# Recurrent sweeps seeded from 16-bit inputs, with exact projections made later and biases added by ScalarE

## The chip, the cores and the metric

The kernel runs on all 8 cores of one Trainium2 chip. Each core works on 4 of the 32 sequences and needs nothing from the others. The metric is the device time of the slowest core, in microseconds (us). A core has a TensorE for matmuls into PSUM (8 banks of 512 f32 columns), VectorE, ScalarE and GpSimd for elementwise work, and SyncE, which issues DMAs. Each engine takes its instructions in the order in which they are written; engines wait for each other by semaphores.

## What is computed

A GRU over 128 time steps, then a small mixture of experts. The state of a step depends on the state before:

```python
Xz = jnp.einsum('btc,hc->tbh', X, Wxz) + bxz   # Xr, Xh likewise
def step(H, xs):
    xz, xr, xh = xs
    Z = jax.nn.sigmoid(xz + H @ Whz.T + bhz)
    R = jax.nn.sigmoid(xr + H @ Whr.T + bhr)
    H_tilda = jnp.tanh(xh + R * H @ Whh.T + bhh)
    H_new = Z * H + (1.0 - Z) * H_tilda
    Y = H_new @ Whq.T + bhq
    return (H_new, Y)
...
x = x + _L0_cond_ref(x, cond_1024, ...)   # the GRU
x = x + _L1_cond_ref(x, cond_1024, ...)   # shared and routed experts
```

## The kernel before

The kernel doesn't walk the 128 steps. It guesses all states, computes all gates from them at once, and gets new states from these gates by a scan along time; after enough such sweeps the states stand still. The channels (128) lie on the partitions. A row is one sequence, 128 time steps; a core has B = 4 rows and N = 512 columns, in CHUNKS = 2 halves of 256 columns. An item is one row in one sweep, numbered through: items 0 to 3 are the first sweep, which has no recurrent part, items 4 to 31 are seven rounds with 16-bit states and weights, items 32 to 59 are seven full sweeps in f32. At the end GpSimd compares the last two sweeps; if a state moved by more than 2^-16, a loop of 128 exact sweeps would follow, which doesn't run with this data.

PSUM holds for each gate (R, Z, H) and each half one bank, `gate_bank[gate][c]`. For each sweep such a bank is first seeded with the input projection of its 256 columns and then the recurrent matmul of each of its two rows adds its 128 columns. What is done for an item:

- TensorE: R and Z of the item (`gate_of_item`), after an odd item the seeds of R and Z of a half (`seeds_of_gates`), one item later the seed of H (`seed_of_cand`), then H of the item before (`cand_of_item`). Two rows of a half share a bank, so the matmul of the second row waits until ScalarE has read the first.
- ScalarE: cand of the item two before (tanh, L563), r (L557) and z (L560) of this item (sigmoid).
- VectorE: update from z and cand (L647), reset = r x state (L643), the scan (L651).

The input projections with both biases are made once, at the start: six f32 matmuls (L332) from x_sb and w_in_sb into the gate banks; ScalarE and VectorE add the bias and keep the result in SBUF in f32 (`in_full`, L538 and L808); VectorE and GpSimd round them to `in_high` for TensorE (L817, L897), and GpSimd computes for H the rest, `cand_low` (L901). A seed of a round is a matmul of an identity with `in_high` (all matmuls of these kinds stand at L292). For the full sweeps H is seeded from `in_high` and `cand_low`; R and Z are copied from `in_full` into their banks by ScalarE (`refill_r`, L571) and VectorE (`refill_z`, L839). Since the projections have their bias already, the activations of the rounds and full sweeps read no bias.

Loads: SyncE issues x (half 0), small (biases, condition), x (half 1), the identity, w_rec, and once w_rec has landed the experts' weights (L264 to L272); ScalarE issues w_in, one DMA for each gate (L527). GpSimd rounds w_rec to 16 bits (L895). Small matmuls on constants (`keep_warm`) fill TensorE's waits at the start and in the first round.

## Time and profile before

| | us |
|---|---|
| median of 3 runs | 78.88 (78.8, 78.88, 79.16) |
| the profiled execution | 78.16 |
| its span, core 0 (slowest) | 76.4 |
| spans of cores 1 to 7 | 74.7, 75.5, 75.8, 75.3, 75.3, 74.9, 75.7 |
| PE, DVE, ACT, POOL busy, core 0 | 70.3, 61.7, 53.1, 7.9 |

The span goes from the first to the last instruction of a core; 1.8 us of the profiled execution lie around it. Busy times add up the durations of instructions, and neighbours on one engine overlap, so how far apart two instructions start says more of what an engine can do than how long one lasts. In the views PE is TensorE, DVE VectorE, ACT ScalarE, POOL GpSimd, SP SyncE; a q behind an engine's name is its queue of DMA issues.

### The profile page before, as it was taken

To read this page: it belongs to the slowest core of one execution; us is meant where nothing else is said; L and a number is where in the kernel's file an instruction comes from. 1 tells how busy PE (TensorE), PEld (TensorE's weight loads), DVE (VectorE), ACT (ScalarE), POOL (GpSimd) and SP (SyncE) were. 2 spreads that over 40 slices of the span, in tenths; PEclk is the share of its full clock that TensorE was granted. 3 is DMA by queue.
4 is the path that set the end of the run, shared out by engine and by line. 5 is a ranking of instruction groups with operands and counts; after the bars stand their busy time and mean duration, and the time that the engine had idled before them with its cause. 6 is when DMAs were issued, how large, how long until landed. Compare 5 with 4: busy or idle time off the path is not lost.

```text
span 76.4 us, 1797 instructions; the slowest of 8 cores (74.7 to 76.4 us)
## 1 busy us (share of the span) xinstructions
PE 70.3 (92%) x520; PEld 59.4 (78%) x520; DVE 61.7 (81%) x257; ACT 53.1 (69%) x205; POOL 7.9 (10%) x14
## 2 busy tenths in 40 slices
PE   6799999888999998999999999999999999999940
PEld 6677777555767665999999999999989888767820
DVE  1015989989999999999999999999985599959220
ACT  0725686798999999899999999999840686170000
POOL 0002066200000000000000000000005970000000
PEclk9999999999999999999999999999999999999999
DMA  0861793000000000000000000000000000000022
GB/s 0 225 101 55 146 294 100 0 0 9 0 0 0 0 0 9 0 0 4 0 0 0 9 0 0 4 0 0 0 13 0 0 0 0 0 0 0 0 75 76
DMA packets 1631, 2.14 MB, mean 28 GB/s; under 512 B 444, under 2 KB 1492, under 8 KB 1620
## 3 DMA queue, kind: packets, MB, share of 16 engines
q1 hardware_dynamic: 1188, 1.81, 9.3%
q10 hardware_dynamic: 432, 0.20, 0.9%
q8 instruction: 5, 0.08, 0.5%
q14 instruction: 6, 0.05, 0.2%
HBM read 1.74 MB, written 0.26 MB: 26 GB/s over the span
## 4 chain that ended last, share of the span: by engine, by line
PE 66%; DVE 18%; issue 6%; DMA 4%; ACT 2%; DVEq 0%
PE bank L292 36%; PE bank L408 9%; PE bank L332 7%; DVE update L647 6%; DVE state_round L651 6%; DVE reset_round L643 5%; PE bank L468 5%; DMA w_in_sb<-w_in 4%; PE bank L462 3%; PE bank L322 1%; PE bank L413 1%; PE bank L455 1%; PE bank L424 1%; ACT in_full L538 1%; DVE out_sb L761 1%
## 5 line engine op out<-in xcount | busy, mean ns | idle before, releaser
L292 PE MATMUL bank<-state_full,w_rec_sb 128*128 128x128 f32 x112 | 19.4, 296 | 0.2 <-DVE state_full L651 0.2
L563 ACT ACTIVATE cand<-bank 128x128 f32<-128x128 f32 x56 | 15.5, 276 | 3.0 <-PE bank L292 2.3
L292 PE MATMUL bank<-in_high,ident_round 128*128 128x256 f32 x56 | 17.0, 345 | 0.2 <-DVE in_high L817 0.2
L647 DVE SCALAR_TENSOR_TENSOR update<-z_gate,cand 128x128 f32<-128x128 f32 x60 | 16.9, 281 | 0.1
L292 PEld LDWEIGHTS bank<-state_full,w_rec_sb 128*128 128x128 f32 x112 | 15.1, 189 | 0.8 <-ACT bank L571 0.3
L560 ACT ACTIVATE z_gate<-bank 128x128 f32<-128x128 f32 x56 | 15.6, 279 | 0.0
L651 DVE TENSOR_TENSOR_SCAN state_round<-z_gate,update 128x129 f16<-128x129 f32 x28 | 11.9, 427 | 0.0
L651 DVE TENSOR_TENSOR_SCAN state_full<-z_gate,update 128x129 f32<-128x129 f32 x28 | 11.7, 417 | 0.0
L292 PE MATMUL bank<-reset_full,w_rec_sb 128*128 128x128 f32 x56 | 10.9, 276 | 0.0
L292 PEld LDWEIGHTS bank<-in_high,ident_round 128*128 128x128 f32 x56 | 9.6, 190 | 0.7 <-DVE in_high L817 0.3
L292 PE MATMUL bank<-state_round,w_rec_round 128*128 128x128 f16 x56 | 8.3, 223 | 0.7 <-DVE state_round L651 0.3
L292 PEld LDWEIGHTS bank<-reset_full,w_rec_sb 128*128 128x128 f32 x56 | 8.6, 191 | 0.2 <-ACT cand L563 0.2
L557 ACT ACTIVATE r_full<-bank 128x128 f32<-128x128 f32 x28 | 7.8, 277 | 0.8 <-PE bank L292 0.2
L643 DVE TENSOR_TENSOR reset_full<-r_full,state_full 128x128 f32<-128x128 f32 x28 | 7.9, 282 | 0.0
L557 ACT ACTIVATE r_round<-bank 128x128 f16<-128x128 f32 x28 | 7.7, 275 | 0.3
L408 PE MATMUL bank<-x,moe_w 128*128 128x256 f32 x32 | 7.3, 382 | 0.0
L292 PE MATMUL bank<-reset_round,w_rec_round 128*128 128x128 f16 x28 | 6.4, 229 | 0.6 <-DVE reset_round L643 0.2
L643 DVE TENSOR_TENSOR reset_round<-r_round,state_round 128x128 f16<-128x128 f16 x28 | 6.3, 225 | 0.6 <-ACT r_round L557 0.4
L408 PEld LDWEIGHTS bank<-x,moe_w 128*128 128x128 f32 x32 | 6.0, 190 | 0.8
L292 PEld LDWEIGHTS bank<-state_round,w_rec_round 128*128 128x128 f16 x56 | 4.1, 97 | 2.6 <-DVE state_round L651 0.3
L332 PE MATMUL bank<-x_sb,w_in_sb 128*128 128x256 f32 x12 | 5.3, 628 | 0.7 <-DMA w_in_sb<-w_in 0.7
L914 POOL TENSOR_TENSOR change<-state_end,state_full 128x516 f32<-128x516 f32 x1 | 1.3, 1273 | 44.0 <-DVE state_end L651 44.0
(86 smaller groups left out, 90.5 us busy)
## 6 DMA issues: line engine op xcount, KB each, us to landing
moe_w<-w_moe SPq DMA_DIRECT2D x1, 968.0 KB
x_sb<-x_t SPq DMA_DIRECT2D x2, 128.0 KB, 3.2
out_t<-out_sb SPq DMA_DIRECT2D x2, 128.0 KB, 2.5
w_in_sb<-w_in ACTq DMA_DIRECT2D x3, 64.0 KB, 3.1
w_rec_sb<-w_rec SPq DMA_DIRECT2D x1, 192.0 KB, 4.5
small_sb<-small SPq DMA_DIRECT2D x1, 37.5 KB, 2.9
ident_half<-identity SPq DMA_DIRECT2D x1, 32.0 KB, 4.5
sel_sb<-selectors SPq DMA_DIRECT2D x1, 24.0 KB
```

The lines of the kernel that those rows point to most:

```text
L292: return pe.matmul(dst, lhs, rhs, start=start, stop=stop, skip_group_check=True)
L332: pe.matmul(gate_bank[gate][c], w_in_sb[:, gate * P:(gate + 1) * P], tokens(x_sb, c), start=True, stop=True).then_inc(in_done, 1)
L408: return pe.matmul(dst, weights(col), tokens(x1, c), start=True, stop=True)
L462: pe.matmul(out_ps[c], weights(W_SW2 + n * C), hid_s[:, c, n, :], start=(n == 0), stop=False)
L468: mm = pe.matmul(out_ps[c], weights(W_RW2 + pair * C), hid_r[:, c, pair, :], start=False, stop=(pair == PAIRS - 1))
L557: return act.activation(row_tokens(out, b), bank_of(R, b), ACT.Sigmoid)
L560: return act.activation(z_gate[:, b:b + 1, 1:SLOT], by_row(bank_of(Z, b)), ACT.Sigmoid)
L563: return act.activation(row_tokens(cand, b), bank_of(H, b), ACT.Tanh)
L643: return dve.tensor_tensor(by_row(row_tokens(out, b, count)), by_row(row_tokens(r, b, count)), states[:, b:b + count, 0:T], ALU.mult)
L647: return dve.scalar_tensor_tensor(out=update[:, b:b + count, 1:SLOT], in0=z_gate[:, b:b + count, 1:SLOT], scalar=1.0, in1=by_row(row_token ...
L651: return dve.tensor_tensor_scan(out[:, b, 0:SLOT], z_gate[:, b, :], update[:, b, :], 0.0, ALU.mult, ALU.subtract)
L914: pool.tensor_tensor(change[:, :], state_end[:, :, :].rearrange("p b t -> p (b t)"), state_full[:, :, :].rearrange("p b t -> p (b t)"), AL ...
```

## The change

- The first sweep and the seeds of the rounds are made from 16-bit copies of x and of the input weights (`x_half`, `w_in_half`): a seed is now one matmul of w_in_half with x_half, without a bias. VectorE casts x, ScalarE the weights of Z and H, GpSimd those of R.
- `in_full` and `in_high` are gone. The exact projections are made by f32 matmuls during the rounds (`whole_inputs`): H's two halves behind items 8 and 10 into bank 7, Z's behind 12 and 14 into bank 6, R's behind 16 and 18 into bank 7 again. ScalarE rounds H's to `cand_high`, VectorE computes `cand_low`; Z and R stay in PSUM and are copied from there for the full sweeps.
- The projections have no bias, so each r, z and cand activation of the rounds and full sweeps adds it (`bias=bias_of(...)`, a column of `bias_sum` in SBUF).
- small and x lie in one tile and come by two DMAs, w_in by two instead of three; w_rec is issued third by SyncE, the identity behind it. The cast of w_rec moves from GpSimd to VectorE, the rounding of the identity from VectorE to ScalarE, into item 7.
- 64 instead of 44 small matmuls at the start, 8 ahead of the first round and 6 instead of 20 in its first item.

```diff
-        in_full = sb("in_full", [P, GATES, N])
-        in_high = sb("in_high", [P, GATES, N], F32R)
+        cand_high = sb("cand_high", [P, N], F32R)
...
+        whole_in = {H: banks[7], Z: banks[6], R: banks[7]}
...
-            sp.dma_start(tokens(x_sb, 0), tokens(x_t, 0)).then_inc(x_loaded[0], 16)
-            sp.dma_start(small_sb[:, :], small).then_inc(small_loaded, 16)
-            sp.dma_start(tokens(x_sb, 1), tokens(x_t, 1)).then_inc(x_loaded[1], 16)
+            sp.dma_start(small_x_sb[:, 0:S_END + CN], small_x[:, 0:S_END + CN]).then_inc(x_loaded[0], 16)
+            sp.dma_start(small_x_sb[:, S_END + CN:S_END + N], small_x[:, S_END + CN:S_END + N]).then_inc(x_loaded[1], 16)
+            sp.dma_start(w_rec_sb[:, :], w_rec).then_inc(w_rec_loaded, 16)
+
+            sp.wait_ge(w_rec_loaded, 16)
             sp.dma_start(ident_half[:, :], identity).then_inc(ident_loaded, 16)
...
             def seed(gate, c):
-                add(gate_bank[gate][c], ident_round[:, :], tokens(in_high[:, gate, :], c), start=True)
-
-            def seed_low_of_cand(c):
+                return add(gate_bank[gate][c], in_weights(w_in_half, gate), tokens(x_half, c), start=True)
+
+            def seed_whole_cand(c):
+                add(gate_bank[H][c], ident_round[:, :], tokens(cand_high, c), start=True)
                 add(gate_bank[H][c], ident_round[:, :], tokens(cand_low, c))
+
+            def whole_of(gate, c):
+
+                pe.matmul(tokens(whole_in[gate], c), in_weights(w_in_sb, gate), tokens(x_sb, c), start=True, stop=True).then_inc(whole_done[gate], 1)
...
+            pe.wait_ge(w_zh_halved, 1)
             for c in range(CHUNKS):
-                pe.wait_ge(x_loaded[c], 16)
-                for gate in IN_ORDER:
-                    if c == 0:
-                        pe.wait_ge(w_in_loaded[gate], 16)
-                    pe.matmul(gate_bank[gate][c], w_in_sb[:, gate * P:(gate + 1) * P], tokens(x_sb, c),
-                              start=True, stop=True).then_inc(in_done, 1)
+                pe.wait_ge(x_halved, c + 1)
+                for gate in (Z, H):
+                    seed(gate, c).then_inc(in_done, 1)
+            pe.wait_ge(w_r_halved, 1)
+            for c in range(CHUNKS):
+                seed(R, c)
+            keep_warm(spare, WARM_OPEN)
...
+            def whole_inputs(item):
+
+                if item in (WHOLE_CAND, WHOLE_CAND + 2):
+                    whole_of(H, chunk_of(item))
+                if item in (WHOLE_Z, WHOLE_Z + 2):
+                    whole_of(Z, chunk_of(item))
+                if item in (WHOLE_R, WHOLE_R + 2):
+
+                    pe.wait_ge(low_done, CHUNKS)
+                    whole_of(R, chunk_of(item))
...
                 if item > B:
                     cand_of_item(item - 1)
+                whole_inputs(item)
...
+            act.wait_ge(w_zh_loaded, 16)
+            act.activation(w_in_half[:, 0:2 * P], w_in_sb[:, 0:2 * P], ACT.Copy).then_inc(w_zh_halved, 1)
...
             def r_gate(b, out):
-                return act.activation(row_tokens(out, b), bank_of(R, b), ACT.Sigmoid)
+                return act.activation(row_tokens(out, b), bank_of(R, b), ACT.Sigmoid, bias=bias_of(R))
 
             def z_gates(b):
-                return act.activation(z_gate[:, b:b + 1, 1:SLOT], by_row(bank_of(Z, b)), ACT.Sigmoid)
+                return act.activation(z_gate[:, b:b + 1, 1:SLOT], by_row(bank_of(Z, b)), ACT.Sigmoid, bias=bias_of(Z))
 
             def candidates(b):
-                return act.activation(row_tokens(cand, b), bank_of(H, b), ACT.Tanh)
+                return act.activation(row_tokens(cand, b), bank_of(H, b), ACT.Tanh, bias=bias_of(H))
...
                     c = chunk_of(item)
-                    act.activation(gate_bank[R][c], tokens(in_full[:, R, :], c), ACT.Copy).then_inc(r_seeded, 1)
+                    act.activation(gate_bank[R][c], tokens(whole_in[R], c), ACT.Copy).then_inc(r_seeded, 1)
+
+            def round_cand(item):
+
+                if item == WHOLE_CAND - 1:
+                    act.wait_ge(ident_loaded, 16)
+                    act.activation(ident_round[:, :], ident_half[:, :], ACT.Copy).then_inc(ident_rounded, 1)
+                if WHOLE_CAND + 2 < item <= WHOLE_CAND + 2 + CHUNKS:
+
+                    act.wait_ge(whole_done[H], CHUNKS)
+                    c = item - WHOLE_CAND - 3
+                    act.activation(tokens(cand_high, c), tokens(whole_in[H], c), ACT.Copy).then_inc(high_done, 1)
...
+            dve.wait_ge(x_loaded[1], 16)
+            dve.tensor_copy(tokens(x_half, 1), tokens(x_sb, 1)).then_inc(x_halved, 1)
+            dve.wait_ge(w_rec_loaded, 16)
+            dve.tensor_copy(w_rec_round[:, :], w_rec_sb[:, :]).then_inc(w_rec_rounded, 1)
...
+            def leave_cand(item):
+
+                if WHOLE_CAND + 4 < item <= WHOLE_CAND + 4 + CHUNKS:
+
+                    dve.wait_ge(high_done, CHUNKS)
+                    c = item - WHOLE_CAND - 5
+                    dve.tensor_tensor(tokens(cand_low, c), tokens(whole_in[H], c), tokens(cand_high, c).bitcast(F32), ALU.subtract).then_inc(low_done, 1)
```

VectorE at the start, before, from the adds to the second scan:

```order
L636 TENSOR_TENSOR bias_sum<-small_sb 128x3
L640 TENSOR_SCALAR update<-small_sb 128x4
L843 CAST ident_round<-ident_half 128x128
L808 TENSOR_SCALAR in_full<-bank,bias_sum 128x256
L647 SCALAR_TENSOR_TENSOR update<-z_gate,cand 128x128
L817 CAST in_high<-in_full 128x256
L651 SCALAR_TENSOR_TENSOR state_round<-z_gate,update 128x129
```

The same place now (the update stands at L678, the scan at L682):

```order
L662 CAST x_half<-small_x_sb 128x256
L663 TENSOR_TENSOR bias_sum<-small_x_sb 128x3
L667 TENSOR_SCALAR update<-small_x_sb 128x4
L669 CAST x_half<-small_x_sb 128x256
L671 CAST w_rec_round<-w_rec_sb 128x384
L678 SCALAR_TENSOR_TENSOR update<-z_gate,cand 128x128
L682 SCALAR_TENSOR_TENSOR state_round<-z_gate,update 128x129
```

The casts and adds between updates and scans are gone, and the cast of w_rec stands ahead of the first update.

TensorE in the rounds, items 7 to 9, before:

```order
L292 MATMUL bank<-in_high,ident_round 128x256 x2
L292 MATMUL bank<-reset_round,w_rec_round 128x128
L292 MATMUL bank<-state_round,w_rec_round 128x128 x2
L292 MATMUL bank<-in_high,ident_round 128x256
L292 MATMUL bank<-reset_round,w_rec_round 128x128
L292 MATMUL bank<-state_round,w_rec_round 128x128 x2
```

The same place now; L306 is the helper's new line, L317 the exact projection:

```order
L306 MATMUL bank<-x_half,w_in_half 128x256 x2
L306 MATMUL bank<-reset_round,w_rec_round 128x128
L306 MATMUL bank<-state_round,w_rec_round 128x128 x2
L306 MATMUL bank<-x_half,w_in_half 128x256
L306 MATMUL bank<-reset_round,w_rec_round 128x128
L317 MATMUL bank<-small_x_sb,w_in_sb 128x256
L306 MATMUL bank<-state_round,w_rec_round 128x128 x2
```

The f32 projection stands between the H matmul of an odd item and the R and Z of the next odd one.

ScalarE in items 11 and 12 now; before, the same rows without bias_sum and without the two L599:

```order
L573 ACTIVATE r_round<-bank,bias_sum 128x128
L576 ACTIVATE z_gate<-bank,bias_sum 128x128
L599 ACTIVATE cand_high<-bank 128x256
L579 ACTIVATE cand<-bank,bias_sum 128x128
L573 ACTIVATE r_round<-bank,bias_sum 128x128
L576 ACTIVATE z_gate<-bank,bias_sum 128x128
L599 ACTIVATE cand_high<-bank 128x256
L579 ACTIVATE cand<-bank,bias_sum 128x128
```

The copies to cand_high stand in the row of ScalarE's gates, each ahead of a cand.

## Rows read from the trace of the kernel before

**Rows 1.** The cores: span and mean granted TensorE clock of each.

```profile
core 0: 76.4 us, clock 1.000
core 1: 74.7 us, clock 1.000
```

**Rows 2.** Stretches, core 0: us, PE, PEld, DVE, ACT, POOL, PEclk, DMA share, GB/s.

```profile
4.00:9.30 5.30, 5.30 (x14) 4.22 (x14) 2.92 (x11) 2.37 (x6) 0.66 (x1) 1.00 0.48 94
...
14.60:30.50 15.90, 14.81 (x102) 10.23 (x102) 15.66 (x70) 14.73 (x70) 0.00 (x0) 1.00 0.01 2
30.50:55.50 25.00, 24.93 (x198) 24.44 (x199) 25.00 (x100) 24.04 (x99) 0.00 (x0) 1.00 0.01 1
```

**Rows 3.** Timeline of ScalarE, core 0: start, duration, engine, line, operation.

```profile
9.66 0.27 ACT L557 ACTIVATE r_round<-bank 128x128 f16<-128x128 f32 x1
...
20.54 0.28 ACT L557 ACTIVATE r_round<-bank 128x128 f16<-128x128 f32 x1
20.72 0.27 ACT L560 ACTIVATE z_gate<-bank 128x128 f32<-128x128 f32 x1
...
21.90 0.28 ACT L557 ACTIVATE r_round<-bank 128x128 f16<-128x128 f32 x1
...
31.07 0.28 ACT L557 ACTIVATE r_full<-bank 128x128 f32<-128x128 f32 x1 [0.20 <-PE bank L292]
```

**Rows 4.** Timeline of the rounds, core 0, VectorE and one matmul.

```profile
20.42 0.42 DVE L651 TENSOR_TENSOR_SCAN state_round<-z_gate,update 128x129 f16<-128x129 f32 x1
...
20.76 0.27 DVE L647 SCALAR_TENSOR_TENSOR update<-z_gate,cand 128x128 f32<-128x128 f32 x1
...
20.79 0.23 PE L292 MATMUL bank<-reset_round,w_rec_round 128*128 128x128 f16 x1
...
20.94 0.22 DVE L643 TENSOR_TENSOR reset_round<-r_round,state_round 128x128 f16<-128x128 f16 x1
...
21.08 0.42 DVE L651 TENSOR_TENSOR_SCAN state_round<-z_gate,update 128x129 f16<-128x129 f32 x1
```

**Rows 5.** Timeline of VectorE in the full sweeps, core 0: two scans, two items apart.

```profile
38.14 0.42 DVE L651 TENSOR_TENSOR_SCAN state_full<-z_gate,update 128x129 f32<-128x129 f32 x1
...
39.91 0.42 DVE L651 TENSOR_TENSOR_SCAN state_full<-z_gate,update 128x129 f32<-128x129 f32 x1
```

**Rows 6.** Groups by form, core 0: count, busy us, mean ns, idle before.

```profile
L839 DVE COPY bank<-in_full 128x256 f32<-128x256 f32 x14 | 5.7, 404 | 0.0
...
L538 ACT ACTIVATE in_full<-bank,bias_sum 128x256 f32<-128x256 f32 x4 | 1.8, 482 | 0.4 <-PE bank L332 0.3
...
L594 ACT ACTIVATE silu_tanh<-bank 128x256 f32<-128x256 f32 x4 | 1.5, 379 | 2.3 <-PE bank L408 2.3
```

**Rows 7.** Timeline of ScalarE, core 0: neighbours with a bias, and without.

```profile
9.98 0.85 ACT L538 ACTIVATE in_full<-bank,bias_sum 128x256 f32<-128x256 f32 x2
...
61.78 0.37 ACT L594 ACTIVATE silu_tanh<-bank 128x256 f32<-128x256 f32 x1
62.04 0.59 ACT L599 ACTIVATE gelu<-bank 128x512 f32<-128x512 f32 x1
```

**Rows 8.** Timeline of the opening, core 0.

```profile
2.58 0.43 SPq L268 DMA_DIRECT2D w_rec_sb<-w_rec  x1
...
4.00 5.26 PE L332 MATMUL bank<-x_sb,w_in_sb 128*128 128x256 f32 x12 [0.71 <-DMA w_in_sb<-w_in]
...
7.14 0.66 POOL L895 CAST w_rec_round<-w_rec_sb 128x384 f16<-128x384 f32 x1 [6.72 <-DMA w_rec_sb<-w_rec]
```

**Rows 9.** The page's DMA issues: KB each, median us to landing.

```profile
w_rec_sb<-w_rec SPq DMA_DIRECT2D x1, 192.0 KB, 4.5
```

**Rows 10.** Timeline of ScalarE, core 1: first r gate of the rounds and of the full sweeps.

```profile
8.59 0.28 ACT L557 ACTIVATE r_round<-bank 128x128 f16<-128x128 f32 x1 [0.46 <-PE bank L292]
...
29.58 0.28 ACT L557 ACTIVATE r_full<-bank 128x128 f32<-128x128 f32 x1 [0.20 <-PE bank L292]
```

**Rows 11.** Timeline of TensorE in the experts, core 0: f32 matmuls, two records each.

```profile
60.00 6.29 PE L408 MATMUL bank<-x,moe_w 128*128 128x256 f32 x28
```

More of the change, by code:

```diff
@@ L71, with gru_moe_program @@
 S_END = S_BIAS_REC + GATES
-def gru_moe_program(nc: bass.Bass, x_t, w_in, w_rec, w_moe, small, selectors, identity, out_t):
+WHOLE_CAND, WHOLE_Z, WHOLE_R = 2 * B, 3 * B, 4 * B
+def gru_moe_program(nc: bass.Bass, small_x, w_in, w_rec, w_moe, selectors, identity, out_t):
     with ExitStack() as ctx:
@@ L306, in whole_gate @@
             def whole_gate(gate, data):
-                add(whole_ps[gate][:, :], ident[:, :], in_full[:, gate, :], start=True)
+                add(whole_ps[gate][:, :], in_weights(w_in_sb, gate), x_sb[:, :], start=True)
                 return add(by_row(whole_ps[gate][:, :]), w_rec_sb[:, gate * P:(gate + 1) * P], data, stop=True)
@@ L393, in _ @@
                 if item < 2 * B:
-                    keep_warm(spare, WARM_FIRST if item == B else WARM_ITEM)
-                if closes_chunk(item - 2) and item - 2 >= CB:
+                    keep_warm(spare, WARM_ITEM)
+                if closes_chunk(item - 2):
                     seeds_of_gates(item - 2)
@@ L525, in _ @@
         def _(act):
-            for gate in IN_ORDER:
-                act.dma_start(w_in_sb[:, gate * P:(gate + 1) * P], w_in[:, gate * P:(gate + 1) * P]).then_inc(w_in_loaded[gate], 16)
+            act.dma_start(w_in_sb[:, 0:2 * P], w_in[:, 0:2 * P]).then_inc(w_zh_loaded, 16)
+            act.dma_start(w_in_sb[:, 2 * P:3 * P], w_in[:, 2 * P:3 * P]).then_inc(w_r_loaded, 16)
             act.wait_ge(zeroed, 1)
@@ L869, in _ @@
                 refill_z(item - 1)
+                leave_cand(item)
             experts(0)
```

143 lines of the change are left out of this document (51 added, 92 removed).

## Prediction

> **What bounds the kernel now.** I read the cores first, then the busy times by stretch, then the timelines of ScalarE and VectorE, then the groups by form. The cores differ by 1.7 us, core 0 is the slowest at 76.4 us, and the run took 78.16 us [rows 1]. ScalarE's timeline splits core 0's span into an opening up to the first r gate of a round (9.66), the 28 items of the seven rounds (to the first r_full at 31.07, so 21.41 us), the 28 items of the seven full sweeps (to about 55.5) and the experts [rows 2, 3]. In the rounds a pair of items takes 1.36 us (r gate to r gate, 20.54 to 21.90) [rows 3]. VectorE fills it: scan to update 0.34, update to reset 0.18, reset to scan 0.14, which is 0.66 an item, 1.32 a pair [rows 4]. ScalarE does six activations in that pair and needs little more than its pace from r to z, 0.18, for each: about 1.0 of 1.36. In the table of stretches an engine's busy time counts latencies that overlap, so ScalarE's 14.73 of 15.90 hides that reserve [rows 2]; only the start-to-start times show it. In the full sweeps a pair takes 1.77 us (scan 38.14 to scan 39.91), VectorE and TensorE both full [rows 2, 5]. Whatever is added to ScalarE has about 0.35 us a pair to hide in during the rounds and, with one more copy of 256 columns, some 0.5 in the full sweeps.
>
> **The price of a bias on ScalarE.** This is the term on which all hangs. The four activations that read a bias from SBUF took 482 ns for 256 columns; without one, 256 columns took 379 [rows 6]. That is latency; what counts is how far apart two can start. Two such activations back to back took 0.85 together and the last of them 0.48 to 0.49, so they started 0.36 apart; the tanh and the gelu at 61.78 and 62.04, without a bias, started 0.26 apart [rows 7]. So a bias costs 0.095 us of ScalarE, not only of latency, and it is not hidden by the neighbour. For 128 columns the pace of 0.16 to 0.18 becomes 0.25 to 0.27; I take 0.26. The latency of 0.28 [rows 3] becomes 0.37.
> The Trainium skill, page "ScalarE: Activation LUTs", section "What ACT_TABLE_LOAD costs", gives 93 ns for each per-partition pointer operand, and the trace's 0.095 agrees; but it lets neighbours overlap by only 93 ns, so that 128 columns with a bias would start 0.29 apart. The rows say 0.26, and the rows decide; the other figure is a rival below.
>
> **Part by part, on core 0, against its 76.4 us.**
> 1. *Opening.* Six f32 projections of 5.26 us go from the front [rows 8], with six adds of a bias (four on ScalarE, two on VectorE) and six roundings. In their place stand six 16-bit matmuls, each one pass instead of four, behind casts of x on VectorE and of the weights on ScalarE. These end before w_rec does, so the order's DVE rows decide: the cast of w_rec now stands on VectorE ahead of the first update, and all of it waits for w_rec. It was issued at 2.58 and landed 4.5 later [rows 8, 9]. It now is SP's third issue instead of its fifth, two steps of 0.47 sooner. If it lands as much sooner, that is 6.15; if the bytes of all cores set it, near 7.0. I take 6.3. From there: cast 0.3 of spacing (whole it took 0.66 on GpSimd; VectorE's copy of 256 columns takes 0.40 [rows 6, 8]), update 0.27, scan 0.42, a matmul 0.23 [rows 4], and handoffs of 0.06 (w_rec landed at 7.08, GpSimd started at 7.14), five of them. Together 1.5: the first r gate at 7.8 instead of 9.66, **-1.9** (-1.1 to -2.3). Core 1 started it at 8.59 [rows 10], so it gains 0.8 only.
> 2. *Rounds: pace.* From the first r gate to the first r_full there are 84 gate activations, each now with a bias: 84 x 0.26 = 21.8 us (21.0 to 22.7). All of it is ScalarE's own, so the pair goes to 1.56 and VectorE with its 1.32 waits.
> 3. *Rounds: what is added to ScalarE.* One rounding of the identity (0.17), two copies to cand_high (0.26 each), and the two refills of R that were hidden before (0.26 each): 1.2.
> 4. *Rounds: what is added elsewhere.* Six f32 projections of 256 columns on TensorE; 28 records, that is 14 such matmuls, took 6.29 [rows 11], 0.45 each. Each stands behind a cand matmul and ahead of the R of an odd item. That R waits anyway until ScalarE has read its bank: from one r gate to the next ScalarE is busy for 3 x 0.26 = 0.78, and the hand round (0.37 latency, two handoffs, 0.23 of matmul) takes 0.72. Hence a matmul that is late by more than 0.06 holds ScalarE up. TensorE has roughly 0.3 us of holes an item, so 0.15 of 0.45 is my share, 0 and 0.45 the ends: 0.9 (0 to 2.7). The two subtractions to cand_low come from GpSimd to VectorE: 0.3 to 0.4 each (its copy of 256 columns [rows 6]), against 0.24 that VectorE now has free in a pair: 0.2. The seeds are matmuls of 256 columns in the same places as before, now from 16-bit operands, and TensorE does not set the pace of the rounds: nothing. Filling the line, as rows of the first sweep come only one per update and scan: 0.5. The stage is 21.8 + 1.2 + 0.9 + 0.2 + 0.5 = 24.6, against 21.41: **+3.2** (+1.1 to +5.5).
> 5. *Full sweeps.* ScalarE's pair is six activations and a refill, 6 x 0.26 + 0.28 = 1.84 (1.77 to 1.90) against 1.77: 14 x 0.07 = **+1.0** (0 to +2.0). The refills now read PSUM instead of SBUF. VectorE's copy from SBUF took 404 ns, ScalarE's read of 256 columns of PSUM 379 [rows 6]; I see no more than 0.1 in it, and VectorE and TensorE have 0.07 of room in the longer pair: nothing, at worst 0.4.
> 6. *Experts.* No bias, no other order: 0.
> Edits with no term: the shared tile of small and x (one DMA less), w_in in two DMAs, ident behind w_rec (first needed in item 7, several us after it), 64 warm matmuls instead of 44 while TensorE only waits.
> Sum: -1.9 + 3.2 + 1.0 = **+2.3** on core 0, 78.7; core 1, whose stage took 20.99 (8.59 to 29.58 [rows 10]), gets -0.8 + 3.6 + 1.0 on 74.7, 78.5, so the cores draw level and core 0 still stands for the slowest. The profiled run lay 0.7 below the median of the runs (78.16 against 78.88); the change is put on the median: 78.88 + 2.3 = 81.2, and I say **81.1 us**.
>
> **Rivals.**
> *A, the bias is hidden (faster).* If an activation with a bias overlaps its neighbour so that 128 columns still start under 0.225 apart (0.68 / 3), ScalarE stays below VectorE and the rounds keep 0.68. The opening then counts whole, and the stage is 28 x 0.68 + 0.5 + about 1.1 for steps 3 and 4 = 20.6 against 21.4. Core 0: -1.9 - 0.8 = -2.7; but core 1 only -0.8 - 0.4: the slowest core falls to about 74, the time to 76.5. For: no activation of 128 columns with a bias is in the trace. Against: the 0.36 of two neighbours with one [rows 7]. Chance 0.11.
> *B, ScalarE bound, but tight (about the same).* Activations at 0.25, 0.3 for the projections, w_rec at 6.0: opening -2.2, stage 21.0 + 1.2 + 0.3 + 0.1 + 0.5 = 23.1 or +1.7, full sweeps +0.3: -0.2 on core 0, 78.7, or 78.1 to 79.3. Chance 0.14, a third of it below 78.49.
> *C, bias activations 0.29 apart*, because 128 columns overlap by 0.08 of their 0.37 and not by the 0.10 to 0.12 that the rows show. This is what the figures of the page named above would give. Rounds +84 x 0.03 = 2.5, full sweeps another 2.5: 86. Chance 0.04.
> *D, a slow TensorE.* On core 0 the opening's projections ran at half the pace (5.26 us for 12 records, against 6.29 for 28 records of the same size [rows 8, 11]), which is 1.2 against 2.4 GHz by their durations although the granted clock reads 1.00 there [rows 2]. TensorE now has less to do and longer waits before w_rec. If it goes through the first rounds at that pace, each of three matmuls in the hand round costs 0.05 more and the projections twice as much: +2 to +3, so 83.5. Chance 0.05.
> *E, the states don't settle.* Rounds from 16-bit inputs leave the full sweeps further to go; if a state still moves by more than 2^-16 in the last sweep, the loop of 128 turns runs, each at least one sweep of all rows, hundreds of us. Carrying the sweeps through with the roundings that the tile types declare, the largest change in the last sweep is 5.5e-6 against 5.3e-6 before and a bound of 1.5e-5. Chance 0.01.
> The forecast has the rest, 0.65.
>
> **How the numbers follow.** The likeliest case gives 81.1. Below it lie A and B, above it C and D; the forecast's own bounds are 79.4 to 83.3 (step 4's projections and the full sweeps carry most of it). The range for 8 in 10 is 78.7 to 83.4: it takes in the upper half of B and the lower half of D. A measurement here can tell about 0.5%, 0.4 us, from no change. Faster (below 78.49): A and a third of B, 0.15. Within 0.5% (to 79.27): most of the rest of B, and the forecast's thin end, 0.11. Slower: 0.74.
>
> **What would show it.** Right: in the rounds, ScalarE's rows start about 0.26 apart with VectorE waiting for cand, pairs of 1.5 to 1.6 us; cand rows last 0.37 instead of 0.28; the first r gate near 7.8, the first r_full near 32.4; full-sweep pairs of 1.80 to 1.90 with fewer idle places on ScalarE. Wrong: rounds' pairs near 1.36 (A); r gates that start late behind the f32 projections by 0.3 or more (step 4 too small); the first r gate after 8.6, which is w_rec landing no sooner than before (step 1); matmul rows at double length in the rounds (D).

## The result, and the profile after

The changed kernel takes **82.6 us** (median of 4 runs, 82.22 to 83.09) against 78.84 us (4 runs, 78.39 to 79.16): 1.051 times the time before, interval 1.046 to 1.057. It is slower by 3.8 us; forecast was 81.1 us, slower by 2.2. The profiled execution took 82.97 us; its slowest core is core 7 with 81.1 us, while core 0 took 79.8. Of e1, e4 and e14 below, most executions were over 1.5% slower than the fastest of the same kernel, so the time given for each is that of its one fast execution, and the medians of all were 86.47, 83.35 and 82.61 us.

The cores first, as in [rows 1]: spans, and the granted clock of TensorE, which was 1.000 on nearly all cores before.

```profile
core 0: 79.8 us, clock 0.957
core 1: 79.6 us, clock 0.979
...
core 5: 80.2 us, clock 1.000
...
core 7: 81.1 us, clock 0.937
```

ScalarE's timeline on core 0 gives the same marks as [rows 3]: the first r gate of the rounds, the last r gates of the rounds, the first r gate of the full sweeps.

```profile
7.73 0.37 ACT L573 ACTIVATE r_round<-bank,bias_sum 128x128 f16<-128x128 f32 x1 [0.65 <-PE bank L306]
...
25.20 0.40 ACT L579 ACTIVATE cand<-bank,bias_sum 128x128 f32<-128x128 f32 x1
25.47 0.40 ACT L573 ACTIVATE r_round<-bank,bias_sum 128x128 f16<-128x128 f32 x1
25.72 0.41 ACT L576 ACTIVATE z_gate<-bank,bias_sum 128x128 f32<-128x128 f32 x1
25.97 0.41 ACT L579 ACTIVATE cand<-bank,bias_sum 128x128 f32<-128x128 f32 x1
26.22 0.42 ACT L573 ACTIVATE r_round<-bank,bias_sum 128x128 f16<-128x128 f32 x1
...
33.45 0.44 ACT L573 ACTIVATE r_full<-bank,bias_sum 128x128 f32<-128x128 f32 x1
```

In the middle rows each activation starts 0.25 after the one before it, whatever it is: ScalarE now sets the pace, where it had room before (a pair of items 1.55 instead of 1.36). Read the stages off the marks, before and after: the opening took 9.66 and now takes 7.73, the rounds 21.41 and 25.72, the full sweeps (to the start of the last scan) 26.6 and 27.8, and the experts 18.7 and 18.6. VectorE's scans in the full sweeps, as in [rows 5], stand 1.84 apart instead of 1.77:

```profile
44.54 0.42 DVE L682 TENSOR_TENSOR_SCAN state_full<-z_gate,update 128x129 f32<-128x129 f32 x1
...
46.38 0.42 DVE L682 TENSOR_TENSOR_SCAN state_full<-z_gate,update 128x129 f32<-128x129 f32 x1
```

The rounds' first items are the odd part. There the pairs take 2.4 to 2.6 us, and the table of stretches (its columns as in [rows 2], core 0) shows why: between 9 and 14 us TensorE was granted 0.56, that is mostly its lower level of 1.2 GHz. It was back at its full level between 16 and 17 us (on core 1 between 13 and 14). Ahead of the first round it had waited 0.7 us for the first scan, 1.0 on core 1, 1.5 on core 7 and 2.0 on core 2, but only 0.2 to 0.4 on cores 3, 5 and 6, which were at the lower level as well (they had waited 0.8 to 1.5 us ahead of some of their seeds). Core 5 is one of these although its record reads 1.000: its pairs of 2.4 to 2.5 us and its projections of 1.17 are those of the lower level.

```profile
9.00:14.00 5.00, 4.92 (x35) 3.22 (x33) 3.33 (x14) 3.70 (x15) 0.24 (x1) 0.56 0.65 146
```

An exact projection and what it holds up, core 0, the timelines of TensorE and ScalarE:

```profile
14.47 1.17 PE L317 MATMUL bank<-small_x_sb,w_in_sb 128*128 128x256 f32 x2
15.43 0.42 PE L306 MATMUL bank<-state_round,w_rec_round 128*128 128x128 f16 x2
```

```profile
14.73 0.38 ACT L579 ACTIVATE cand<-bank,bias_sum 128x128 f32<-128x128 f32 x1
15.78 0.37 ACT L573 ACTIVATE r_round<-bank,bias_sum 128x128 f16<-128x128 f32 x1 [0.67 <-PE bank L306]
```

A projection stands in TensorE's queue ahead of the next item's R; at the lower level its two records span 1.17 and R starts 0.96 after it. ScalarE, with nothing else ready, stood idle for 0.67. Behind a later projection, at the full level, the gap between cand and r is shorter, but still twice the 0.25 of the others:

```profile
19.08 0.45 ACT L579 ACTIVATE cand<-bank,bias_sum 128x128 f32<-128x128 f32 x1
19.62 0.37 ACT L573 ACTIVATE r_round<-bank,bias_sum 128x128 f16<-128x128 f32 x1
```

Over all six projections, core 0's r gates came 0.80, 0.80, 0, 0.29, 0.29 and 0.24 us later than at that pace, 2.4 in all.

### The profile page after: what moved, and what is told of

Its sections match the earlier page's. It is cut to its first block, busy times and chain, and to the rows that moved or that the text cites. A ratio compares the mean times of both kernels' runs of the same rounds, so it can differ in the third digit from the quotient of the medians.

```text
span 81.1 us, 1843 instructions; the slowest of 8 cores (79.6 to 81.1 us)
## 1 busy us (share of the span) xinstructions
PE 72.0 (89%) x534; PEld 58.1 (72%) x534; DVE 63.4 (78%) x254; ACT 59.8 (74%) x205; POOL 5.3 (6%) x10
## 4 chain that ended last, share of the span: by engine, by line
PE 67%; ACT 19%; DMA 6%; DVE 2%; issue 2%; SPq 1%
PE bank L306 40%; PE bank L431 9%; ACT r_round L573 7%; DMA w_rec_sb<-w_rec 6%; ACT cand L579 6%; ACT z_gate L576 5%; PE bank L491 5%; PE bank L317 4%; PE bank L485 3%; PE bank L334 1%; PE bank L478 1%; PE bank L436 1%; PE bank L447 1%; PE bank L341 1%; ACT cand_high L599 1%
## 5 line engine op out<-in xcount | busy, mean ns | idle before, releaser
L579 ACT ACTIVATE cand<-bank,bias_sum 128x128 f32<-128x128 f32 x56 | 23.6, 422 | 1.3 <-PE bank L306 1.1
L576 ACT ACTIVATE z_gate<-bank,bias_sum 128x128 f32<-128x128 f32 x56 | 23.8, 425 | 0.1
L306 PE MATMUL bank<-state_full,w_rec_sb 128*128 128x128 f32 x112 | 20.0, 304 | 0.2 <-DVE state_full L682 0.2
L678 DVE SCALAR_TENSOR_TENSOR update<-z_gate,cand 128x128 f32<-128x128 f32 x60 | 17.3, 289 | 2.2 <-ACT cand L579 1.8
L306 PEld LDWEIGHTS bank<-state_full,w_rec_sb 128*128 128x128 f32 x112 | 16.3, 198 | 0.5 <-ACT bank L588 0.3
L573 ACT ACTIVATE r_round<-bank,bias_sum 128x128 f16<-128x128 f32 x28 | 11.0, 392 | 3.4 <-PE bank L306 3.0
L573 ACT ACTIVATE r_full<-bank,bias_sum 128x128 f32<-128x128 f32 x28 | 12.5, 446 | 0.1
L306 PE MATMUL bank<-reset_full,w_rec_sb 128*128 128x128 f32 x56 | 12.4, 303 | 0.2 <-ACT cand L579 0.2
L682 DVE TENSOR_TENSOR_SCAN state_round<-z_gate,update 128x129 f16<-128x129 f32 x28 | 11.8, 423 | 0.1
L682 DVE TENSOR_TENSOR_SCAN state_full<-z_gate,update 128x129 f32<-128x129 f32 x28 | 11.8, 421 | 0.0
L306 PE MATMUL bank<-state_round,w_rec_round 128*128 128x128 f16 x56 | 9.9, 239 | 2.1 <-DVE state_round L682 1.5
L306 PE MATMUL bank<-x_half,w_in_half 128*128 128x256 f16 x42 | 10.3, 319 | 0.0
L306 PE MATMUL bank<-reset_round,w_rec_round 128*128 128x128 f16 x28 | 6.8, 244 | 3.3 <-ACT cand L579 3.2
L306 PEld LDWEIGHTS bank<-state_round,w_rec_round 128*128 128x128 f16 x56 | 5.1, 106 | 6.4 <-DVE w_rec_round L671 1.6
L306 PEld LDWEIGHTS bank<-reset_full,w_rec_sb 128*128 128x128 f32 x56 | 8.8, 198 | 1.1 <-ACT cand L579 0.4
L306 PEld LDWEIGHTS bank<-reset_round,w_rec_round 128*128 128x128 f16 x28 | 2.9, 105 | 6.9 <-ACT cand L579 6.4
L588 ACT ACTIVATE bank<-bank 128x256 f32<-128x256 f32 x14 | 6.7, 476 | 0.0
L334 PE MATMUL bank<-const-bfloat16-1.0 128*64 128x64 bf16 x96 | 5.9, 233 | 0.8 <-PEq L971 0.8
```

Source lines behind the costliest of these rows:

```text
L306: return pe.matmul(dst, lhs, rhs, start=start, stop=stop, skip_group_check=True)
L334: pe.matmul(bank[0:WARM_COLS, 0:WARM_COLS], one, one, start=True, stop=True)
L573: return act.activation(row_tokens(out, b), bank_of(R, b), ACT.Sigmoid, bias=bias_of(R))
L576: return act.activation(z_gate[:, b:b + 1, 1:SLOT], by_row(bank_of(Z, b)), ACT.Sigmoid, bias=bias_of(Z))
L579: return act.activation(row_tokens(cand, b), bank_of(H, b), ACT.Tanh, bias=bias_of(H))
L588: act.activation(gate_bank[R][c], tokens(whole_in[R], c), ACT.Copy).then_inc(r_seeded, 1)
```

## The experiments

Stages below are read like those above, from the trace of one core: from the first r gate of the rounds to the first of the full sweeps, and on to the last scan. The ratio is to the kernel before as measured beside each run, where it took 78.17 to 78.84 us. A late pair is one near the end of the rounds, behind the projections.

| kernel | time, us | against before | rounds | late pair | full sweeps | core |
|---|---|---|---|---|---|---|
| before | 78.84 | 1 | 21.4 | 1.36 | 26.6 | 0 |
| after | 82.6 | 1.051 (1.046 to 1.057) | 25.7 (25.0 on core 1) | 1.55 | 27.8 | 0 |
| e1 bias on before | 82.97 | - | 24.2 | 1.62 | 27.8 | 0 |
| e2 no bias (not the reference's result) | 77.96 | 0.990 (0.986 to 0.994) | 21.1 (22.8 on core 1) | 1.31 | 26.6 | 6 |
| e4 warm | 81.22 | - | 24.1 | 1.55 | 27.9 | 1 |
| e5 16-bit projections | 81.23 | 1.034 (1.028 to 1.039) | 23.9 | 1.55 | 27.8 | 0 |
| e6 cast on GpSimd | 82.32 | 1.051 (1.046 to 1.056) | 25.8 | 1.55 | 27.6 | 0 |
| e3 bias by TensorE, 2 rows | 100.14 | 1.278 (1.273 to 1.283) | 40.8 | 2.58 | 27.8 | 0 |
| e8 e3 with early projections | 98.33 | 1.268 (1.260 to 1.275) | 36.7 | 2.58 | 28.2 | 0 |
| e9 as e3, 128 rows | 79.89 | 1.022 (1.018 to 1.026) | 22.8 | 1.46 | 27.4 | 0 |
| e11 e9 with early projections | 80.9 | 1.036 (1.030 to 1.042) | 22.4 | 1.46 | 27.4 | 0 |
| e12 r, z by TensorE | 80.96 | 1.031 (1.026 to 1.036) | 24.4 | 1.55 | 26.6 | 1 |
| e13 r by TensorE | 81.53 | 1.040 (1.037 to 1.044) | 25.1 | 1.53 | 26.6 | 7 |
| e14 seeds behind cand | 81.19 | - | 22.8 | 1.38 | 26.6 | 0 |

**e1: the bias alone, on the kernel before.**

```diff
-                return act.activation(row_tokens(out, b), bank_of(R, b), ACT.Sigmoid)
+                return act.activation(row_tokens(out, b), bank_of(R, b), ACT.Sigmoid, bias=zeros[:, 0:1])
...
```

z and cand alike.

> The kernel before, with one edit: the r, z and cand activations of the rounds and of the full sweeps read a per-partition bias tile that holds zeros, so the numbers computed stay the same. Opening, projections and roundings stay where they were. Theory T1 (mine: the bias costs ScalarE 0.07 to 0.09 us an activation, and makes ScalarE the bound of both stages): rounds' pairs go from 1.36 to 1.5 to 1.55, full pairs from 1.77 to 1.80 to 1.85, and the run from 78.8 to about 82.3 (81.5 to 83). Rival T2 (what the changed kernel lost is TensorE's, by the f32 projections in the rounds and the halved granted clock there; the bias is hidden beside VectorE): pairs stay 1.36 and 1.77, the run 78.8. Rival T3 (half and half): 80.5.

Its stretch of rounds 2 to 7, to be held against [rows 2], has ScalarE busy throughout, and TensorE at its full level:

```profile
14.60:33.90 19.30, 16.37 (x108) 10.54 (x108) 18.25 (x73) 19.30 (x73) 0.00 (x0) 1.00 0.00 1
```

Four neighbours of its ScalarE timeline in the rounds:

```profile
26.18 0.38 ACT L563 ACTIVATE cand<-bank,zeros 128x128 f32<-128x128 f32 x1
26.43 0.39 ACT L557 ACTIVATE r_round<-bank,zeros 128x128 f16<-128x128 f32 x1
26.68 0.39 ACT L560 ACTIVATE z_gate<-bank,zeros 128x128 f32<-128x128 f32 x1
27.04 0.37 ACT L563 ACTIVATE cand<-bank,zeros 128x128 f32<-128x128 f32 x1
```

Adding zeros costs 2.8 us in the rounds (24.19 against 21.41) and 1.2 in the full sweeps. The time goes from 78.75 to 82.97, which is as much as the whole loss of the change, with nothing else of it. T2 would have 78.8 and falls. Pairs are 1.62, not 1.50 to 1.55: five of six activations start 0.25 apart, and one, cand behind z, 0.36. The cand matmul there stands behind two seeds of TensorE.

**e2: the changed kernel without the bias.**

```diff
-                return act.activation(row_tokens(out, b), bank_of(R, b), ACT.Sigmoid, bias=bias_of(R))
+                return act.activation(row_tokens(out, b), bank_of(R, b), ACT.Sigmoid)
...
```

> The changed kernel, with the bias operand taken from the r, z and cand activations of the rounds and of the full sweeps (the first sweep keeps it; biases are left out of the computation from the second sweep on). Projections in the rounds, refills from PSUM and the new opening stay. T1: the bias's 84 x 0.08 in the rounds and some 1.0 in the full sweeps come back as far as VectorE allows: rounds' pairs 1.36, full pairs 1.77, the run about 79.3 (78.5 to 80). T2: the projections and the slow clock stay, so about 82. If the low granted clock of TensorE stems from long pairs, it should also be gone here.

77.96 us, lower than either theory had it; the kernel leaves the biases out from the second sweep on, so its result is off and only its time is of use. ScalarE in the rounds on core 6:

```profile
24.90 0.28 ACT L579 ACTIVATE cand<-bank 128x128 f32<-128x128 f32 x1
25.08 0.27 ACT L573 ACTIVATE r_round<-bank 128x128 f16<-128x128 f32 x1
25.23 0.28 ACT L576 ACTIVATE z_gate<-bank 128x128 f32<-128x128 f32 x1
25.50 0.28 ACT L579 ACTIVATE cand<-bank 128x128 f32<-128x128 f32 x1
```

Starts 0.15 to 0.27 apart with gaps between. So the rest of the change (opening, 16-bit seeds, projections in the rounds, refills from PSUM) is a gain of 0.8, and the bias costs 4.6. My guess that the low clock comes with the long pairs was wrong: six cores fell to the lower level here too, four by the record and cores 0 and 5 by their matmuls' length (two f16 records of 256 columns span 0.61 there at 11 us and 0.38 at 13), though the record reads 1.000. The two cores that kept the full level, 6 and 7, did the rounds in 21.1; core 1, at 0.954, in 22.8.

**e4: keep TensorE at work in the opening.**

```diff
-WARM_UP, WARM_OPEN, WARM_ITEM = 64, 8, 6
+WARM_UP, WARM_OPEN, WARM_FIRST, WARM_ITEM = 64, 56, 20, 6
...
-                    keep_warm(spare, WARM_ITEM)
+                    keep_warm(spare, WARM_FIRST if item == B else WARM_ITEM)
```

> The changed kernel with more warm matmuls: 56 instead of 8 after the seeds, while TensorE waits for the 16-bit recurrent weights, and 20 instead of 6 after the first item of the rounds. Question: does the granted clock of 0.5 to 0.66 between 9 and 14 us follow from TensorE's wait of 1.5 us before the first r gate, and what does it cost? T1 with the clock as the reason that the stage took 1.1 longer on core 0 than step 4 said: granted clock 1.00 in 9 to 14, first pairs of the rounds 1.6 to 1.9 instead of 2.4, the run 1.0 to 1.5 shorter, 81.3. T2: 79.5. If the fall comes from something else (the sparse first sweep of the rounds): no change, 82.6.

The same stretch of 9 to 14 us, core 0, now granted 1.00, with 1.0 us more work of ScalarE and VectorE in it:

```profile
9.00:14.00 5.00, 4.23 (x45) 2.86 (x45) 4.28 (x17) 4.70 (x18) 0.57 (x2) 1.00 0.62 197
```

The rounds take 24.1 on seven cores, against 25.0 to 26.0. The low clock thus cost 0.9 to 1.9 us a core, and 1.4 of the time of 81.22. But the filler is a fixed count and bites back: in every other execution one core took 1.3 to 2.6 us more than all the rest. In the profiled one this was core 4, where the 56 matmuls took 3.20 us; on the others they took 1.96 (timeline of TensorE, core 4):

```profile
7.04 0.42 PE L306 MATMUL bank<-x_half,w_in_half 128*128 128x256 f16 x1
7.39 3.20 PE L334 MATMUL bank<-const-bfloat16-1.0 128*64 128x64 bf16 x56
```

56 matmuls of 64 columns in 3.2 us are 57 ns each, though the record grants 1.00 there; on the other cores they are 35 ns each. The first r gate came at 10.85 instead of 7.6 to 8.2, and the run took 83.76. By the Trainium skill, "TensorE: Matmul & The Clock Gate", section "Back-to-back issue gap", the lower level would give columns / 1.2 GHz, here 53 ns as an estimate, and the higher 29 ns. Core 4's 57 agrees with the lower level; the 35 of the others is above the Trainium skill's figure for the higher one, and the measurement decides. The durations, not the record, told the level.

**e5: the projections in 16 bit.** The six projections of the rounds in one pass; the full sweeps then add a rounded projection.

```diff
-                pe.matmul(tokens(whole_in[gate], c), in_weights(w_in_sb, gate), tokens(x_sb, c), start=True, stop=True).then_inc(whole_done[gate], 1)
+                pe.matmul(tokens(whole_in[gate], c), in_weights(w_in_half, gate), tokens(x_half, c), start=True, stop=True).then_inc(whole_done[gate], 1)
```

> The changed kernel with the six projections of the rounds taken from the 16-bit x and input weights, one pass each instead of four (so the full sweeps add a rounded projection). T1: this is step 4's term, forecast at 0.9; with the halved granted clock in those items it may be 1.5: the run about 81.3 (80.9 to 81.9). T2: 80 or less. If ScalarE has run ahead enough: 82.4 or more.

81.23, 1.4 below the changed kernel, as the theory with the halved clock said. The low clock itself stayed (0.934 to 0.978 on six cores), but ScalarE's waits of 0.67 are gone: the third pair of core 0, r gates at 11.78 and 14.23 in the changed kernel (2.45), takes 1.80 here.

**e6: step 1's cast elsewhere.**

```diff
-            dve.wait_ge(w_rec_loaded, 16)
-            dve.tensor_copy(w_rec_round[:, :], w_rec_sb[:, :]).then_inc(w_rec_rounded, 1)
...
+            pool.wait_ge(w_rec_loaded, 16)
+            pool.tensor_copy(w_rec_round[:, :], w_rec_sb[:, :]).then_inc(w_rec_rounded, 1)
```

> The changed kernel with the cast of the recurrent weights on GpSimd instead of VectorE, where it stood ahead of the first update (it still waits for the same transfer; only the first update and scan no longer wait for it). Step 1's term: the updates and scans of the first sweep can start at about 6.4 instead of 6.9, but TensorE needs the cast too, and GpSimd's takes 0.66: first r gate within 0.2 of 7.7 to 8.0, the run 82.2 to 82.8 (T1 and T2 alike). If the opening were worth more than step 1 gave it: 81.8 or less.

82.32, inside the forecast, though the first r gates came a little sooner than expected, at 7.1 to 8.0 instead of 7.7 to 8.5. None of it shows in the time: the kernel before took 78.28 when measured beside it, and the ratio is 1.051 here as for the changed kernel. Step 1 is no large term.

**e3 and e9: TensorE adds the bias.** Each seed of the rounds gets one matmul more, and the full sweeps take the bias in their refills.

```diff
-                return add(gate_bank[gate][c], in_weights(w_in_half, gate), tokens(x_half, c), start=True)
+                add(gate_bank[gate][c], in_weights(bias_half, gate), ones_half[:, :], start=True)
+                return add(gate_bank[gate][c], in_weights(w_in_half, gate), tokens(x_half, c))
```

> The changed kernel with the same biases added elsewhere. Rounds: each seed is two matmuls, the biases first (two rows of 16-bit biases times rows of ones, 256 columns) and then x times the input weights, so r, z and cand read no bias. Full sweeps: the bias enters with the refill of R (ScalarE), the refill of Z (VectorE) and the rounding of the cand projection, once per chunk instead of at every activation. Projections in the rounds stay. T1: close to the run without any bias (77.96), plus 42 seeds' extra matmul of about 0.11 us, of which TensorE's holes hide most, plus 0.09 for some of the 14 refills: 78.4 (77.9 to 79.2). T2: no better than 81, because TensorE gets yet more to do.

100.14 us, far outside everything expected. The rounds took 40.8. Core 0 by stretches:

```profile
5.00:9.00 4.00, 3.92 (x25) 1.91 (x26) 2.17 (x7) 1.68 (x5) 0.62 (x3) 0.74 0.54 179
9.00:15.00 6.00, 6.00 (x44) 3.67 (x44) 3.91 (x15) 3.08 (x15) 0.24 (x1) 0.50 0.15 58
15.00:25.00 10.00, 10.00 (x42) 4.94 (x41) 4.80 (x19) 4.46 (x20) 0.00 (x0) 0.50 0.01 2
```

TensorE is at its lower level through all rounds, and ScalarE is busy for about half of the time. e9 makes two tiles higher; besides, GpSimd now zeroes the bias tile before it casts the two rows into it:

```diff
-        bias_half = sb("bias_half", [2, GATES * P], F16)
-        ones_half = sb("ones_half", [2, CN], F16)
+        bias_half = sb("bias_half", [P, GATES * P], F16)
+        ones_half = sb("ones_half", [P, CN], F16)
```

> The kernel e3_bias_by_tensor with one edit: the bias matmul takes 128 rows instead of 2; the other 126 rows of the bias tile are zeros and all rows of the ones tile are ones, so each seed adds the same numbers. In e3 TensorE ran at its lower level (granted clock 0.50) through the rounds, and the run took 100.1 us. Two theories for that: K, that matmuls of 2 rows do not count as work for the granted clock; then here it stays at 1.00 for most of the rounds, and the run falls to 78 to 80. W, that one more matmul at each seed lengthens the hand round between ScalarE and TensorE and the clock falls with the longer pairs, whatever its rows: then 97 or more again.

Two of the same stretches in e9, core 0:

```profile
9.00:15.00 6.00, 5.75 (x59) 4.01 (x55) 5.12 (x21) 4.79 (x24) 0.26 (x1) 1.00 0.47 153
15.00:25.00 10.00, 9.55 (x81) 6.56 (x81) 9.36 (x38) 8.02 (x39) 0.00 (x0) 1.00 0.01 3
```

79.89 us: 20 us between 2 rows and 128, of which 126 hold zeros in the weights. W falls, as TensorE's instructions and their order are the same; the clock and the time came as K said. The groups by form (core 0; count, busy us, mean ns) show it for the bias matmul, in e3 and then in e9:

```profile
L310 PE MATMUL bank<-ones_half,bias_half 2*128 2x256 f16 x42 | 15.8, 376 | 1.0 <-POOL bias_half L914 1.0
```

```profile
L311 PE MATMUL bank<-ones_half,bias_half 128*128 128x256 f16 x42 | 10.5, 272 | 1.4 <-POOL bias_half L917 1.4
```

**e8 and e11: the exact cand projections in the opening**, right behind the seeds, in e3 and in e9.

```diff
+            for c in range(CHUNKS):
+                whole_of(H, c)
             keep_warm(spare, WARM_OPEN)
...
-                if item in (WHOLE_CAND, WHOLE_CAND + 2):
-                    whole_of(H, chunk_of(item))
...
-                    keep_warm(spare, WARM_ITEM)
+                    keep_warm(spare, WARM_FIRST if item == B else WARM_ITEM)
```

> The kernel e3_bias_by_tensor, and in it the two exact projections of the candidates moved from the first rounds into the wait for the recurrent weights (right behind the seeds), with 20 warm matmuls instead of 6 after the first item. T1: TensorE works instead of waiting for 1.5 us, the granted clock stays 1.00 between 9 and 14 us, two of six projections leave the rounds (some 0.4): 1.0 to 1.4 below e3, about 77.2 (76.6 to 78.2), which is below the kernel before. If in the opening TensorE runs at its lower level, the two projections take 2.3 us instead of 0.9 and push the first r gate back by about 0.8: 78.5.

> The kernel e8_bias_tensor_h_early with the same edit (bias matmuls of 128 rows, zeros below the second). Theory K: 1.0 below e9, that is 77 to 78.5, near or below the kernel before. Theory W: 95 or more.

98.33 and 80.9 us: both missed. Seven cores of e8 kept the full level until 15 to 20 us and then fell to the lower one as e3 did. Core 7 rose to it at 14 us and kept it until 31, with matmuls of 2 rows all the while, so K isn't the whole account: matmuls of 2 rows don't bring the lower level by themselves. And core 7 shows a second price, at the full level (a stretch of 2 us, then TensorE's timeline in it):

```profile
21.00:23.00 2.00, 2.00 (x15) 1.24 (x14) 2.00 (x8) 1.32 (x6) 0.00 (x0) 1.00 0.00 0
```

```profile
22.49 0.28 PE L310 MATMUL bank<-ones_half,bias_half 2*128 2x256 f16 x1
22.70 0.28 PE L310 MATMUL bank<-x_half,w_in_half 128*128 128x256 f16 x1
22.91 0.28 PE L310 MATMUL bank<-ones_half,bias_half 2*128 2x256 f16 x1
```

Where matmuls of 2 and of 128 rows alternate, one starts 0.21 us after the other; with 128 rows in both it is 0.11 (e9's timeline below, also at the full level). At the lower level it is 0.32 in e3 and 0.21 with 128 rows throughout (the opening of e14). The one late pair of e8's core 7 that is wholly at the full level took 1.84 against the 1.46 of e9; those at the lower level took 2.58, as in e3. So of the 1.12 us that a late pair of e3 is longer than one of e9, about 0.38 comes with the change of height and about 0.74 with the clock.

In e11 the rounds gained 0.35 over e9 (22.40 against 22.75), but on four cores the first r gate came after 10 us instead of 8.1 to 8.5. On these TensorE was at its lower level from the seeds on, here TensorE's timeline on core 1 and then on core 0, at the full level:

```profile
7.87 0.42 PE L311 MATMUL bank<-x_half,w_in_half 128*128 128x256 f16 x1
8.08 1.73 PE L323 MATMUL bank<-small_x_sb,w_in_sb 128*128 128x256 f32 x4
10.11 0.28 PE L311 MATMUL bank<-state_round,w_rec_round 128*128 128x128 f16 x2
```

```profile
6.82 0.27 PE L311 MATMUL bank<-x_half,w_in_half 128*128 128x256 f16 x1
6.93 1.03 PE L323 MATMUL bank<-small_x_sb,w_in_sb 128*128 128x256 f32 x4
```

On core 1 the twelve seed matmuls also started 0.21 apart instead of 0.11. Work put into a wait is free only while it is shorter than the wait, at either level of the clock.

**e12, e13 and e14: in search of a faster version.** e12 leaves cand's bias on ScalarE and adds those of r and z by TensorE; e13 only that of r; e14 is e9 with the seeds behind the cand matmul in TensorE's queue. All three add the bias to the exact projections once, so the refills are plain copies again.

```diff
+                add(tokens(whole_in[gate], c), in_weights(bias_exact, gate), ones_half[:, :], start=True)
+                add(tokens(whole_in[gate], c), in_weights(w_in_sb, gate), tokens(x_sb, c), stop=True).then_inc(whole_done[gate], 1)
```

In e12 and e13, `BY_TENSOR` is (R, Z) or (R,):

```diff
+                return {} if gate in BY_TENSOR or item >= FULL_ITEM else {"bias": bias_of(gate)}
```

In e14:

```diff
+                late = 2 * B <= item < FULL_ITEM
+                if not late:
+                    seeds()
...
+                if late:
+                    seeds()
```

> A version that may beat both kernels, built from what the runs showed: in the rounds the biases of r and z are added by TensorE (one more matmul of 128 rows at each of their seeds), the bias of cand stays on ScalarE; the exact projections get their bias once, from a matmul of 16-bit parts (high and low), so the refills are plain copies again and the full sweeps read no bias; the biases enter the first seeds only after them, while TensorE waits for the recurrent weights; GpSimd casts those. From e9_bias_128_rows (79.89): full sweeps 27.4 to 26.6 (as in e2_no_bias_after), rounds' pairs 1.46 to about 1.38, opening 0.3 sooner, six more matmuls of 0.11 at the projections: 79.9 - 0.8 - 0.7 - 0.3 + 0.3 = 78.4 (77.4 to 79.0). If TensorE's extra work is what makes 1.46 and cand's bias adds its own 0.09 twice: 79.2.

> The kernel e12_split_rz_tensor, but only r's bias is added by TensorE in the rounds; z and cand keep theirs on ScalarE. ScalarE's pair is then 2 x 0.16 + 4 x 0.25 = 1.32, level with VectorE's 1.32, and TensorE has one more matmul a chunk instead of two. If the pieces of ScalarE overlap with the waits as they did in the kernel before: pairs of 1.36 to 1.40, 78.0 (77.2 to 78.8). If ScalarE close to full adds queueing: 1.45, 79.2.

> The kernel e9_bias_128_rows with two edits. First, the exact projections get their bias once, from one more matmul of 16-bit high and low parts, so the refills of the full sweeps are plain copies again. Second, from the second round on, the seeds stand behind the cand matmul in TensorE's queue instead of ahead of it (the full sweeps keep their order). In e9's trace the pairs of rounds are 1.46 against 1.31 without any bias, and the cand matmul (ready when reset ends) stands behind four seed matmuls of 0.11. If that queue is the price: pairs 1.35 to 1.40, stage 22.8 to about 21.9, full sweeps 27.4 to 26.6: 79.9 - 0.9 - 0.8 + 0.2 = 78.4 (77.8 to 79.0). If the seeds then delay the next r gate by as much: pairs 1.46, 79.3. If the seed now lies on the path from ScalarE's read of the bank to the next gate at both chunks: above 79.9.

e12 took 80.96, e13 81.53: both missed. The full sweeps came back to 26.6 as said, but the late pairs stayed at 1.53 to 1.55. Most cores also fell to the lower level in the first rounds again, which e9 had not: in e12 their rounds took 25.7 to 26.4, those of the three others 24.4 to 24.7. In the late pairs ScalarE is idle in places (e12, core 1):

```profile
28.25 0.28 ACT L607 ACTIVATE z_gate<-bank 128x128 f32<-128x128 f32 x1
28.52 0.37 ACT L610 ACTIVATE cand<-bank,bias_sum 128x128 f32<-128x128 f32 x1
28.78 0.27 ACT L604 ACTIVATE r_round<-bank 128x128 f16<-128x128 f32 x1
28.94 0.28 ACT L607 ACTIVATE z_gate<-bank 128x128 f32<-128x128 f32 x1
29.37 0.37 ACT L610 ACTIVATE cand<-bank,bias_sum 128x128 f32<-128x128 f32 x1 [0.15 <-PE bank L312]
```

There the wait ends with TensorE. e9's TensorE on core 1 shows the queue: the reset ended at 27.80, and its cand matmul started at 28.19, behind four matmuls of two seeds.

```profile
27.76 0.27 PE L311 MATMUL bank<-ones_half,bias_half 128*128 128x256 f16 x1
27.87 0.27 PE L311 MATMUL bank<-x_half,w_in_half 128*128 128x256 f16 x1
27.97 0.27 PE L311 MATMUL bank<-ones_half,bias_half 128*128 128x256 f16 x1
28.08 0.27 PE L311 MATMUL bank<-x_half,w_in_half 128*128 128x256 f16 x1
28.19 0.22 PE L311 MATMUL bank<-reset_round,w_rec_round 128*128 128x128 f16 x1
```

e14 put the seeds behind it, and the late pair fell from 1.46 to 1.38, as that reading said. But the stage didn't get shorter, 22.8 against a forecast of 21.9: the pairs that hold projections, now with one more matmul each, took 1.75 to 1.97 against 1.69 to 1.99 in e9. Six cores were at the lower level in the first rounds and took 24.1 to 24.6. Its time, 81.19, missed by 2.8, most of it in the opening: the bias rows, 51 KB where e9 loaded 3 KB, landed at 6.3 instead of before 5.0 on core 0, all first seeds waited for them and then ran at the lower level, and the first r gate came at 10.56 instead of 8.08. With e9's opening the same sum would be some 78.7 (81.19 less 2.5), an estimate and not run, against 78.31 for the kernel before, measured beside e14. No version that computes the reference beat the kernel before.

## Why the prediction was right, and where it was not

The direction and its mechanism held: the bias takes ScalarE from an engine with room to the one that sets the pace. The size was short by 1.5 us, and it was not further off because errors of two signs partly cancelled. By its steps, on core 0:

1. *Opening*, forecast -1.9 with the first r gate at 7.8: -1.93, 7.73; w_rec's transfer let the cast start at 6.30. Core 1, forecast -0.8: 7.86 from 8.59, -0.73.
2. *Pace*, 0.26 an activation: 0.25, so 21.0 instead of 21.8. The 0.29 that the figures of the Trainium skill give ("ScalarE: Activation LUTs", section "What ACT_TABLE_LOAD costs") did not come: starts of 0.25 in every saturated stretch. Latency rose to 0.37 as forecast, but to 0.39 to 0.46 in the rounds where the engine was saturated.
3. *More on ScalarE*, 1.2: 0.8. The two copies to cand_high took 0.26 each and one refill 0.31; the identity's rounding fell into a wait for TensorE, and the second refill behind the first r gate of the full sweeps.
4. *Elsewhere*, 1.6 with 0.15 for each projection: **this is the term that failed.** It priced a projection at 0.45 and its delay at a third of that. The six delays came to 2.4 instead of 0.9. Two of them were 0.80, where TensorE was at its lower level, the two records spanned 1.17 and ScalarE waited 0.67; but three more were 0.24 to 0.29 at the full level, nearly twice the 0.15. The lower level also held up a cand at 11.52 by 0.6. e4 (clock kept) puts the lower level at 0.9 to 1.9 a core, e5 (one pass) the projections at 1.4 of the time. The lower level was on the list as rival D, at a chance of 0.05: [rows 2] read 1.00 through the whole opening, and although D names the longer waits, the sum gave them nothing. My reading now is that the projections of the opening also kept TensorE at work, which e4's fillers bear out, but it is not shown alone: the change also took the warm matmuls of the first item from 20 to 6, e4 puts 20 back and 48 more ahead of the rounds, and its two fillers were not tried apart.
5. *Full sweeps*, +1.0: +1.2, by the 0.07 a pair that step 5 said (1.84 against 1.77), and e2 gives it all back. (The sweeps before ended later than the 55.5 that the prediction reads: the last scan started at 57.65. No term hangs on it.)
6. *Experts*, 0: 18.6 against 18.7.

The stage came to 25.7 instead of 24.6: 0.8 too much in step 2, 0.4 too much in step 3, and some 2.3 too little in step 4, of which 1.5 is the projections' delay.

Rival A (the bias is hidden) fell with e1; B had the right pace of 0.25, but not the projections; C fell; D came true alongside the forecast, in the first rounds; E did not occur. The remaining 0.4 between core 0 and the time is the slowest core: the page's slices of core 7, some 2 us each and in tenths, have a second dip of the clock at about 35 us, and it took 1.3 more than core 0; its full sweeps took 28.8 instead of 27.8. What brings this dip is open.

```profile
PEclk9999955589999999858999999999999999999999
```

## What to carry to other kernels

An operand that is free by itself is not free on an engine that has six short instructions in every pair of items: read the start-to-start time of neighbours, multiply by the count, and compare with the pace. When work is taken away ahead of a critical stretch, ask what TensorE does in the hole: here 5.3 us of projections gave way to waits, and TensorE was then at half its clock for some 4 to 7 us of the first rounds. And what is added to TensorE's queue holds up the matmul behind it that the other engines wait for, as the queue is in order: a pair took 1.46 with the bias seeds ahead of that matmul and 1.38 with them behind it.
